# Two loops on the engines of a four-layer kernel replaced by straight programs

**Profile.** How to read it: one execution, slowest core, us unless ns; L and a number is a source line. 1 busy time by engine, 2 the same in 40 slices (tenths; PEclk the granted TensorE clock), 3 DMA queues, 4 the chain that set the end, 5 groups by cost and what they waited for, 6 DMA issues and landing times. The chain is left out here.

```text
span 2188.5 us, 33555 instructions
## 1 busy us (share of the span) xinstructions
PE 1770.6 (81%) x10687; PEld 1132.2 (52%) x10687; DVE 1416.3 (65%) x2100; ACT 1231.0 (56%) x2080; POOL 1133.9 (52%) x1025
## 2 busy tenths in 40 slices
PE   5637999995777457577887999989999999999968
PEld 2414777785643146463463455555555555555544
DVE  2475777761351668684416888878887878888831
ACT  3264333343243636433535877777777777777743
POOL 1053555425000066421113788878787878888860
PEclk7577999996688789898899999999999999999979
DMA  1212222221000000000411899999999999999970
GB/s 27 61 36 71 78 78 78 78 61 39 7 11 8 4 2 0 3 1 4 123 38 29 146 160 152 158 154 163 153 163 157 158 163 159 158 163 160 168 138 20
DMA packets 630959, 193.09 MB, mean 88 GB/s; under 512 B 591553, under 2 KB 622034, under 8 KB 630814
## 3 DMA queue, kind: packets, MB, share of 16 engines
q1 hardware_dynamic: 621062, 167.25, 43.5%
q0 software_dynamic: 8224, 23.51, 3.5%
q10 hardware_dynamic: 1528, 0.37, 0.1%
HBM read 36.90 MB, written 12.48 MB: 23 GB/s over the span
## 5 line engine op out<-in xcount | busy, mean ns | idle before, releaser
L2847 DVE TENSOR_REDUCE half_max<-scores 128x1 f32<-128x1024 f32 x512 | 613.9, 1219 | 127.0 <-PE scores L2676 119.6
L2593 POOL TENSOR_TENSOR p_low<-p,p_high 128x2048 f16<-128x2048 f32 (+15 forms) x256 | 576.2, 2251 | 147.4 <-ACT p_high L2777 134.5
L2762 ACT ACTIVATE p<-scores,exp_bias 128x1024 f32<-128x1024 f32 (+7 forms) x384 | 317.5, 861 | 82.2 <-DVE exp_bias L2852 80.6
L2676 PE MATMUL scores<-k_high,q_pair 128*128 128x512 f16 x1024 | 306.1, 380 | 69.5 <-ACT p L2762 51.7
L2777 ACT ACTIVATE p_high<-p 128x2048 f16<-128x2048 f32 (+15 forms) x256 | 282.5, 1104 | 41.3 <-DMA pT_high<-p_high 36.0
L2676 PE MATMUL scores<-k_low,q_pair 128*128 128x512 f16 x1024 | 305.8, 380 | 0.0
L2696 PEld LDWEIGHTS scores<-v_pair,pT_high 128*128 128x128 f16 x2176 | 152.3, 99 | 102.7 <-issue 68.5
L2696 PE MATMUL scores<-v_pair,pT_low 128*128 128x129 f16 x2176 | 186.4, 222 | 9.2 <-DMA pT_low<-p_low 9.1
L2696 PE MATMUL scores<-v_pair,pT_high 128*128 128x129 f16 x2176 | 188.7, 222 | 3.6 <-DMA pT_high<-p_high 2.9
L2696 PEld LDWEIGHTS scores<-v_pair,pT_low 128*128 128x128 f16 x2176 | 147.8, 99 | 43.3 <-DMA pT_low<-p_low 12.1
L2676 PEld LDWEIGHTS scores<-k_low,q_pair 128*128 128x128 f16 x1024 | 99.8, 97 | 122.8 <-issue 2.2
(11 more groups left out here) (486 smaller groups left out, 3320.7 us busy)
## 6 DMA issues: line engine op xcount, KB each, us to landing
pT_high<-p_high SPq DMA_TRANSPOSE x256, 3.6
pT_low<-p_low SPq DMA_TRANSPOSE x256, 3.8
slots<-zero_row SPq DMA_DIRECT2D x1, 3036.0 KB, 14.4
slot_rows<-slots SPq DMA_DIRECT2D x23, 132.0 KB, 2.4
slots_out<-expert_out SPq DMA_DIRECT2D x23, 128.0 KB, 1.8
w_up<-in_L_ffn_inter_w_dram SPq DMA_DIRECT2D x1, 2048.0 KB
dispatched<-moe_rows SPq DMA_DIRECT2D x1, 1024.0 KB
slot_rows<-dispatched SPq DMA_DIRECT2D x4, 256.0 KB, 3.9
```

The source lines that it names most:

```text
L2593: pool.tensor_tensor(flat(pl[:, buf, b0:b0 + n, :]), flat(p32[:, buf, b0:b0 + n, :]), flat(ph[:, buf, b0:b0 + n, :]), ALU.subtract).then_i ...
L2676: mm = pe.matmul(ps[:, b.start + i, :], q, k[:, par, cs(2 * half + i)], start=start, stop=not start)
L2762: act.activation(flat(p32[:, buf, b0 + first:b0 + first + w, :]), flat(ps[:, banks(p, half), :])[:, 0:w * P], ACT.Exp, bias=bias[:, p:p + ...
L2847: dve.tensor_reduce(mx[:, p % 2, half:half + 1], flat(ps[:, b[half], :]), AX.X, ALU.max, negate=True)\
```

**Starting point.**

| | value |
|---|---|
| time, median of 3 runs | 2175.07 us (2172.19 to 2177.26) |
| time of the profiled execution | 2190.24 us |
| its span in the trace | 2188.5 us |
| TensorE busy | 1770.6 us (81%) |
| VectorE busy | 1416.3 us (65%) |
| ScalarE busy | 1231.0 us (56%) |
| GpSimd busy | 1133.9 us (52%) |
| window attention's steps in the span | about 789 to 908 us |
| latent attention's steps in the span | about 925 to 990 us |

**Reference program.**

```python
# local: blocks of 32 queries against 64 keys (their own block and the one before), 16 heads of 8
Q, K, V = heads(x @ wq), heads(x @ wk), heads(x @ wv)
sc = where(mask, einsum('bhnid,bhnjd->bhnij', Qb, Kw) / sqrt(8), -inf)
local = einsum('bhnij,bhnjd->bhnid', softmax(sc), Vw)
# latent: every token against 64 pooled latents, 8 heads of 8
GQ, GK, GV = heads(x @ wgq), heads(pool(x @ wgk)), heads(pool(x @ wgv))
lsc = where(lmask, einsum('bhsd,bhnd->bhsn', GQ, GK) / sqrt(8), -inf)
rem = merge(einsum('bhsn,bhnd->bhsd', softmax(lsc), GV)) @ r_out_w
out = (sigmoid(Q . gate_local) * local + sigmoid(Q . gate_remote) * rem) @ w_out
```

**Change tried.** In both functions `steps` calls the body for every step with a Python number, so that each engine gets all 32 (16) steps as straight code, with constant addresses and constant wait values. The order of the instructions, the buffers and the semaphores are the same.

```diff
@@ l2_window
             def steps(eng, body):
 
-                for s in range(4):
-                    body(s, s)
-                with eng.Fori(1, STEPS // 4 - 1) as i:
-                    for k in range(4):
-                        body(i * 4 + k, k)
-                for k in range(4):
-                    body(STEPS - 4 + k, k)
+                for s in range(STEPS):
+                    body(s, s % 4)
@@ l2_latent
             def steps(eng, body):
 
-                for n in range(4):
-                    body(n, n)
-                with eng.Fori(1, NT // 4 - 1) as i:
-                    for k in range(4):
-                        body(i * 4 + k, k)
-                for k in range(4):
-                    body(NT - 4 + k, k)
+                for n in range(NT):
+                    body(n, n % 4)
```

**Effect.** The edit hardly moved the run time (-0.26%).

With both loops written out the kernel took 2166.09 us (median of 13 runs) beside 2172.19 us for the kernel before (13 runs): ratio 0.9974, 95% interval 0.9961 to 0.9986.

A forecast was written before the change was run, and what follows sets the result against it. The prediction took the window attention's looped stretch as bound by the TensorE-ScalarE round; removing loop costs of about 1.6 us there and 0.16 us in the latent attention gave -1.8 us from 2175.07: 2173.3 us, range 2168.0 to 2178.5.

The forecast's parts named there:

- The pace of the steps: Layer 2's window and latent attention: straight steps run faster than looped ones, saving about 1.6 us and 0.16 us.
- The sum is -1.8 us: Whole kernel: both attention stages' loop costs removed, nothing added to compute or charged for fetching; 0.08% of 2175.07 us.
- Long straight programs run out of fetched instructions, or start later stages less favourably.: Strongest opposing case: half-microsecond stalls in every second of 32 looped steps cost 16 us, about 2189 us; slower 0.08.
- The second half: Part of the opposing case: long straight programs start later stages less favourably; no size of its own.

**Why the forecast of -1.8 us came out too small, and what did it.**

Written-out loops made the two stages 1.70 us shorter, as forecast. The 6.1 us measured in the first comparison hold that, 1.6 us of another stage that ran at a higher clock, and 2.8 us without a shown cause; a second comparison showed no gain.

**The pace of the steps: right in mechanism and size.** The forecast read from the timeline that looped steps of the window attention take 3.66 us and straight ones 3.59, and put the loop's cost at 1.6 us there and 0.16 us in the latent attention. Written out, every full step between the first and the last few takes 3.59 and 3.82 us. From the first to the last copy of turned probabilities the window attention went from 111.51 to 109.97 us and the latent one from 55.92 to 55.76, in both profiles of the changed kernel. That is 1.70 us. In the window attention it stands in TensorE's wait for ScalarE's copy of the turned probabilities, 0.77 to 0.94 us in 12 of the 32 steps of the kernel before and 0.69 us in all steps when written out. It is the only gain that follows the edit in every profile free of a lowered clock in these stages: with one loop alone written out only its own stage got shorter, by the same 1.5 and 0.16 us.

**"The sum is -1.8 us": the step that failed.** The sum held only the pace of the steps in the two changed stages and put everything else at nothing, the stages behind them and the scatter between comparisons. The measured median went down by 6.1 us (2172.19 to 2166.09, ratio 0.9974, 0.9961 to 0.9986), below the range. The named cause, 1.70 us of faster steps, is 0.08% and lies outside that interval. Of the rest, 1.6 us have a place: the gate stage right behind the latent attention took 15.74 us instead of 17.38. Its first products, in the kernel before and in the changed one:

```profile
991.40 3.31 PE L2364 MATMUL gate_logits<-l_q,gate_blocks 128*128 128x512 f32 x4 [1.17 <-PEq L57]
```

```profile
967.50 1.95 PE L2354 MATMUL gate_logits<-l_q,gate_blocks 128*128 128x512 f32 x4 [1.17 <-PEq L57]
```

The granted clock of TensorE over that stage was 0.90 before and 1.00 after, in these windows of the trace (busy time by engine, then the clock):

```profile
991.40:1009.30 17.90, 17.37 (x32) 5.70 (x32) 10.11 (x15) 6.03 (x9) 0.00 (x0) 0.90 0.00 0
```

```profile
967.50:983.80 16.30, 15.77 (x32) 5.21 (x32) 10.10 (x15) 6.02 (x9) 0.00 (x0) 1.00 0.00 0
```

In the kernel before it fell for 3.4 us to the lower of the two levels, 1.2 GHz, just after the stage began, in both its profiles, behind 1.17 us without a matrix product; in the changed kernel, after the same idle time, it stayed at 2.4 GHz. That isn't a property of straight code: two kernels that kept both loops and only had TensorE's loop in layer 3 placed elsewhere had the stage at 15.74 us too. The clock moved other stages in the same way: the attention of layer 1, ahead of all changed code, took 47.3 us at a mean granted clock of 0.86 in two profiles and 43.7 at 0.93 in the changed kernel. Whether the gate stage differed in the timed runs as in the profiles isn't shown. The remaining 2.8 us (6.1 less 1.7 and 1.6) have no cause shown. Unchanged parts scatter by as much: five passes of layer 3's loop took 573.0 and 574.9 us in two profiles of the kernel before, and 572.9 and 571.9 in two of the changed one; from the first projection of layer 2's attention to the window attention's first product it was 26.7 us in both profiles of the kernel before and 25.5 and 25.6 in those of the changed one, but 25.6 and 27.1 in the two others that kept both loops.

**How much of it is real.** A second comparison of the same two kernels gave 2169.03 beside 2169.66 us, ratio 0.9998 (0.9984 to 1.0012), and the unchanged kernel against itself 0.9998 (0.9983 to 1.0013). With TensorE's loop in layer 3 set to the same slot in both, the changed kernel and the kernel before measured 1.0036 and 1.0035 of the kernel before. So the shown effect is the 1.70 us. The second interval leaves room for a gain of 3.5 us at most, so that by it a good part of the 6.1 us of the first comparison was not the change's. Why one comparison gave 0.26% and the other nothing stays open; the mean granted clock of the changed kernel's runs was 0.918 in both.

**The time itself.** The forecast, 2173.3 us with a range down to 2168.0, was counted from 2175.07, the median of three runs. Beside the changed kernel the kernel before had 2172.19 over 13 runs. That is 2.9 of the 7.2 us by which the forecast was too high; the size of the gain is the other 4.3.

**"Long straight programs run out of fetched instructions, or start later stages less favourably."** The first half didn't happen: the straight steps kept 3.59 us. Its price was also added up wrongly: half a microsecond in every second one of 32 steps is 8 us and not 16, which would have given about 2181 us. The second half came close, by a way that the forecast hadn't seen. TensorE's loop in layer 3 fetches nine blocks of 256 instructions in each pass, and its place against the block borders moves with the length of the code ahead. The change lengthens that code by 1014 instructions, four blocks less 10, so the loop hardly moved. With only the window loop written out (859 instructions) the kernel took 2176.62 us beside 2169.66, with only the latent one (155) 2181.93, though each gained in its own stage. Moving the loop's first instruction back to slot 190 of its block took those losses away (1.0003 for the latent loop, 0.9995 for the window loop). Moving it to slot 100 in the kernel before, with all else unchanged, made it 0.35% slower (2178.11 beside 2171.61). The profiles of the four kernels with the bad places have 582 us in five passes of layer 3, the seven profiles of the other kernels 570 to 575.

How the place acts is shown in part. The stalls at the jump are 0.5 us a pass longer with the head at 100, and the waits for transposes grew from 31.8 to 49.5 us. Transposes landed in 3.4 us with no fetch near and in 4.5 us with one started soon after their issue. That a fetch holds back a transpose that somebody waits for fits this, but it isn't shown as the cause: with the head at slot 90 the waits for transposes were 41.5 us and the kernel lost nothing. What all slow placements share is VectorE's longer wait for TensorE's scores, 84 to 86 us in the five passes where the others have 73 to 78. Which fetch does it, and why slot 90 is free of it, wasn't isolated.

**What to carry to other kernels.**

The cost of an engine's loop can be read ahead: compare the pace of steps in the loop with that of the same steps written out at its edges, on the engine that closes the round; here 0.07 us of 3.66, and unrolling gave these stages just that. Then count how far the edit moves every loop behind it against the blocks of 256 instructions: this kernel, whose later loop is fetched again in each pass, came out 0.2 and 0.6% slower with code of another length ahead, and 0.35% by the place alone. A gain of 0.1 to 0.3% from changed code should be compared again with the later loops set to the same slot before it is believed, and a forecast should start from more than three runs.

**What the runs showed of the hardware.**

- TensorE's loop of 1,818 recorded instructions a pass is fetched again in each pass, nine transfers of 16 KB, with 2.1 to 3.7 us of standstill at the jump (55 jumps in eleven profiles). The Trainium skill ("Advanced Engine Details and Errata", ISA Cache) has 128 KB of code for TensorE in 16 KB lines; nothing here measured what is held.
- A DMA transpose with a code fetch started 0.5 to 2.5 us after its issue landed in 4.55 us (median of 75) instead of 3.43 (median of 308 with none near). At the same place of a head the difference was 1.0 us.
- The place of one loop's first instruction in its block of 256, slot 100 instead of one between 190 and 200 (an estimate from the fetches in the traces), cost 0.35% (ratio 1.0035); slot 90 cost nothing (1.0003).
- With register arithmetic and branches of a loop, three of four steps of a window pass took 3.67 instead of 3.59 us, and one of four steps of a latent pass 3.90 instead of 3.82.
- Stages with unchanged code took longer where the granted clock was lower: layer 1's attention 43.7 us at a mean of 0.93 and 47.3 us at 0.86, the gate stage 15.74 us at 1.00 and 17.38 at 0.90.
